# A graph network's passes: the sums into windows one step later

## The chip, the cores and the metric

The kernel runs on one core of a Trainium2 chip. The metric is the device time of one execution in microseconds (us), taken as the median of repeated runs.

## The reference

Three message passes over a graph, a layer norm, one graph transformer layer, another layer norm. 50000 nodes with 128 features, 50000 edges, everything in f32; the edges come sorted by their target `dst`. One pass is:

```python
for _ in range(3):
    e = jnp.concatenate([h[src], h[dst]], axis=-1)
    e = jax.nn.relu(e @ Wm1 + bm1)                     # 256 -> 256
    e = e @ Wm2 + bm2                                  # 256 -> 128
    m = jax.ops.segment_sum(e, dst, num_segments=n_nodes)
    h = jax.nn.relu(jnp.concatenate([h, m], axis=-1) @ Wn + bn)
```

The transformer layer gathers keys, queries and values by the same edges, weighs the values by a clipped exponential per head, sums them by `dst`, and goes on with two batch norms and a feed-forward block.

## The kernel before

The stages run one after the other: `setup`, `start_sums`, then `pass_messages` three times with `update_nodes` between them, `finish_messages`, `attend`, `finish_attention`, `feed_forward`, `finish_output`. The change touches the three passes and, through one shared function and one table, `setup` and `attend`.

A pass works through the edges in 98 steps of 512 edges, four streams (tiles j = 0 to 3) of 128 edges each. Since the edges are sorted by target, the 128 targets of a tile lie in a window of 1, 2, 2 or 3 chunks of 128 rows (`SPANS`), eight chunks in all. A step n has a number b = n mod 2 that says which of two buffers it uses.

What a step does, engine by engine:

- POOL issues four indirect DMAs that gather the source rows (L668), and four DMAs that add window sums into the table in DRAM (L736). In its queue the gathers of step n+3 stand ahead of the adds of step n. The adds of a step wait until the sums are copied (`result_ready`) and until all four adds of the step before have landed (`wait_for_scatters`).
- SP issues the load of the offsets (L778), the four loads of the target windows (L770) and, in the first pass alone, a store of zeros (L919).
- PE (TensorE) runs `first_layer` (L953 on the sources, L957 on the targets), transposes the next step's gathered sources (L943), picks the next step's targets out of the windows with one-hot matrices (L1011), runs `second_layer` (L967), and sums the messages into their windows with one-hot matrices (`sum_windows`, L1025).
- DVE (VectorE) computes half of the hidden layer (`second_hidden`, L1127), adds the bias to the messages (L1139), copies the picked targets (L1132, in the first pass L1134), and builds the one-hot matrices: `find_spread` (L815) for the sums, `find_target_rows` (L804) for the picks.
- ACT (ScalarE) computes the other half of the hidden layer (L1065), copies the transposed sources (L1056), the next row numbers (L1060) and the window sums out of PSUM (L1084).

The engines are ordered by semaphores alone; each engine's own order is written out by hand. For PE it is

```python
first_layer(i, b)
if not last:
    turn_sources(*then)
    pick_targets(*then, [0])
second_layer(i, b)
if not last:
    pick_targets(*then, [1, 2, 3])
sum_windows(i, b)
```

where `then` is the next step. `second_layer` waits for both halves of the hidden layer; `sum_windows` waits for the messages, for its one-hot matrix and until ACT has copied the sums before. There is one buffer of messages, two of nearly everything else.

`attend` has the same frame (gathers, windows, adds by the same functions, L804 and L815 too), with other matmuls between, and its adds are 136 columns wide.

Of the kernel before, what the change touches and what calls it, by code (L numbers as in the profile page):

```python
# [30 lines left out]
I32 = mybir.dt.int32  # L31
# [4 lines left out]
P = 128  # L36
# [33 lines left out]
def chunks_of(j):  # L70

    return slice(FIRST[j], FIRST[j] + SPANS[j])
# [8 lines left out]
def loop(eng, first, end):  # L81

    if end > first:
        yield first
    if end > first + 1:
        with eng.Fori(first + 1, end) as i:  # L86
            yield i
# [7 lines left out]
class Graph:  # L95


    def __init__(self, nc, ctx, args):
# [43 lines left out]
        def dram(name, shape, dt=F32):  # L142
            return nc.dram_tensor(name, shape, dt)
# [8 lines left out]
        self.x1_table = dram("x1_table", (self.NP, D))  # L152
        self.turned_table = dram("turned_table", (self.BLOCKS * P, BLOCK))

        self.offset_table = dram("offset_table", (self.EP,), I32)
        self.base_table = dram("base_table", (self.GROUPS * TILES,), I32)

        def sb(name, shape, dt=F32):
# [35 lines left out]
def setup(g):  # L194
# [3 lines left out]
    with ExitStack() as ctx:  # L198
        def sb(name, shape, dt=F32):
            return ctx.enter_context(nc.sbuf_tensor(name, shape, dt))  # L200
# [15 lines left out]
        base_rows = sb("base_rows", [P, TILES])  # L216
        base_rows_i = sb("base_rows_i", [P, TILES], I32)
        offsets = sb("offsets", [P, GROUP])
        offsets_i = sb("offsets_i", [P, GROUP], I32)
        beyond = sb("beyond", [P, GROUP])  # L220
        outside = sb("outside", [P, GROUP])
        outside_real = sb("outside_real", [P, GROUP])
# [61 lines left out]
        @block.sync  # L284
        def _(sp):

            sp.wait_ge(filled, 2)
            for k, ends in enumerate((g.src, g.dst)):
                sp.dma_start(edge_rows[0:G, k, 0:3 * P].rearrange("g (j q) -> g j q", q=P),
                             ends[0:3 * g.QUARTER].rearrange("(j g q) -> g j q", j=3, q=P)  # L290
                             ).then_inc(ends_loaded, 16)
                sp.dma_start(edge_rows[0:G - 2, k, 3 * P:GROUP],
                             ends[3 * g.QUARTER:g.E - g.TAIL_EDGES].rearrange("(g q) -> g q", q=P)
                             ).then_inc(ends_loaded, 16)
                sp.dma_start(edge_rows[G - 2:G - 1, k, 3 * P:3 * P + g.TAIL_EDGES],
                             ends[g.E - g.TAIL_EDGES:g.E].rearrange("(g q) -> g q", g=1)
                             ).then_inc(ends_loaded, 16)

            sp.wait_ge(offsets_ready, 2)
            gate(g, sp)  # L300
            sp.dma_start(g.offset_table.rearrange("(g e) -> g e", e=GROUP), offsets_i[0:G, :]
                         ).then_inc(offsets_written, 16)
            sp.wait_ge(bases_ready, 2)
            gate(g, sp)
            sp.dma_start(g.base_table.rearrange("(g j) -> g j", j=TILES), base_rows_i[0:G, :]
                         ).then_inc(bases_written, 16)
            sp.wait_ge(bases_written, 16)
            gate(g, sp)
            sp.dma_start(g.bases[:, :], g.base_table.rearrange("(a t) -> a t", a=1)).then_inc(bases_loaded, 16)
            sp.wait_ge(offsets_written, 16)  # L310
            sp.wait_ge(bases_loaded, 16)
# [53 lines left out]
        def _(dve):  # L365
# [14 lines left out]
                              base_rows[0:G, :].unsqueeze(2).broadcast_to([G, TILES, P]),  # L380
                              ALU.subtract).then_inc(offsets_ready, 1)
            dve.wait_ge(offsets_ready, 1)
            dve.tensor_copy(offsets_i[0:G, :], offsets[0:G, :]).then_inc(offsets_ready, 1)

            for j in range(TILES):
                cols = slice(j * P, (j + 1) * P)
# [424 lines left out]
def find_spread(g, s, dve, runs, i, b, spread, combined):  # L811

    combined()
    for j in range(TILES):
        last = dve.tensor_tensor(spread[b][:, chunks_of(j), :].rearrange("p c q -> p (c q)"),  # L815
                                 g.window_col[:, chunks_of(j), :].rearrange("p c q -> p (c q)"),
                                 g.offset_col[:, bass.ds(i * 2 + b, 1), j:j + 1].rearrange("p a t -> p (a t)")
                                 .broadcast_to([P, SPANS[j] * P]),
                                 ALU.is_equal)
    last.then_inc(s["spread_ready"][b], 1)  # L820


# [23 lines left out]
def pass_messages(g, s, k, table, zeros=None):  # L846
# [5 lines left out]
    with ExitStack() as ctx:  # L852
        def sb(name, shape, dt=F32):
            return ctx.enter_context(nc.sbuf_tensor(f"{name}_m{k}", shape, dt))
# [6 lines left out]
        targets_to = [sb(f"targets_to{b}", [P, TILES], I32) for b in range(2)]  # L861
        turned = [sb(f"turned{e}", [P, GROUP]) for e in range(2)]
        hidden = [sb(f"hidden{m}", [P, GROUP]) for m in range(2)]
        messages = sb("messages", [P, TILES, D])
        result = [sb(f"result{b}", [P, TILES, D]) for b in range(2)]
        offsets = [sb(f"offsets{b}", [P, GROUP], I32) for b in range(2)]
        same = [sb(f"same{b}", [P, TILES, P]) for b in range(2)]
        ps_turn = [ps(f"ps_turn{e}") for e in range(2)]
        ps_hidden = [ps(f"ps_hidden{m}") for m in range(2)]
# [70 lines left out]
        def _(pe):  # L940
# [30 lines left out]
            def combine(i, b):  # L971
                n = (i + runs) * 2 + b
                pe.wait_ge(s["messages_ready"], n + 1)
                pe.wait_ge(s["same_ready"][b], i + runs + 1)

                pe.wait_ge(s["result_ready"][1 - b], i + runs + b)
                for j in range(TILES):
                    mm = pe.matmul(ps_sum[0][:, j * D:(j + 1) * D], same[b][:, j, :], messages[:, j, :],
                                   start=True, stop=True)
                mm.then_inc(s["combined"], 1)  # L980

# [34 lines left out]
            def sum_windows(i, b):  # L1016
                n = (i + runs) * 2 + b
                pe.wait_ge(s["messages_ready"], n + 1)
                pe.wait_ge(s["spread_ready"][b], i + runs + 1)

                pe.wait_ge(s["result_ready"][1 - b], i + runs + b)
                for j in halves[0] + halves[1]:
                    u, at = place_of(j)
                    for c in range(SPANS[j]):
                        mm = pe.matmul(ps_sum[u][:, (at + c) * D:(at + c + 1) * D], spread[b][:, FIRST[j] + c, :],  # L1025
                                       messages[:, j, :], start=True, stop=True)
                mm.then_inc(s["combined"], 1)

            def windowed(pe):

                def step(i, b, last):
                    then = (i + b, 1 - b)
                    first_layer(i, b)
                    if not last:
                        turn_sources(*then)
                        pick_targets(*then, [0])
                    second_layer(i, b)
                    if not last:
                        pick_targets(*then, [1, 2, 3])
                    sum_windows(i, b)  # L1040

                turn_sources(0, 0)
                pick_targets(0, 0, [0, 1, 2, 3])
                for i in loop(pe, 0, PAIRS - 1):
                    step(i, 0, False)
                    step(i, 1, False)
                step(PAIRS - 1, 0, False)
                step(PAIRS - 1, 1, True)

            in_its_form(g, pe, general, windowed)  # L1050

# [1 line left out]
        def _(act):  # L1053
# [25 lines left out]
            def copy_window_sums(i, b):  # L1079

                wait_for_scatters(s, act, b, i + runs)
                act.wait_ge(s["combined"], (i + runs) * 2 + b + 1)
                for u in range(2):
                    last = act.copy(window_sums[b][:, 4 * u:4 * u + 4, :].rearrange("p c f -> p (c f)"),  # L1084
                                    ps_sum[u][:, :])
                last.then_inc(s["result_ready"][b], 1)
# [11 lines left out]
            def windowed(act):  # L1098
                def after_picks(i, b):
                    if FETCHED:  # L1100
                        act.wait_ge(s["target_rows_picked"][b], i + runs + 1)
                    next_numbers(i, b)

                def step(i, b, last):
                    first_hidden(i, b)
                    if not last:
                        copy_sources(i + b, 1 - b)
                        after_picks(i + b, 1 - b)
                    copy_window_sums(i, b)

                copy_sources(0, 0)
                after_picks(0, 0)
                for i in loop(act, 0, PAIRS - 1):
                    step(i, 0, False)
                    step(i, 1, False)
                step(PAIRS - 1, 0, False)
                step(PAIRS - 1, 1, True)

            for b in range(2):
                act.copy(numbers[b][:, :], g.gather_rows[:, b, :]).then_inc(s["numbers_ready"][b], 1)  # L1120
# [3 lines left out]
        def _(dve):  # L1124
# [11 lines left out]

            def add_bias(i, b):
                dve.wait_ge(s["messages_summed"], (i + runs) * 2 + b + 1)
                dve.tensor_tensor(messages[:, :, :], ps_msg[:, :].rearrange("p (j c) -> p j c", c=D),  # L1139
                                  g.bm2n_all[:, :].unsqueeze(1).broadcast_to([P, TILES, D]),  # L1140
                                  ALU.add).then_inc(s["messages_ready"], 1)

# [166 lines left out]
def attend(g, s):  # L1309
# [4 lines left out]
    with ExitStack() as ctx:  # L1314
# [19 lines left out]
        messages = [sb(f"messages{b}", [P, TILES, AT]) for b in range(2)]  # L1334
        unused = sb("unused", [P, 1])
        result = [sb(f"result{b}", [P, TILES, AT]) for b in range(2)]
        offsets = [sb(f"offsets{b}", [P, GROUP], I32) for b in range(2)]
        same = [sb(f"same{b}", [P, TILES, P]) for b in range(2)]
        windows = [sb(f"windows{b}", [P, CHUNKS, D]) for b in range(2)]
        target_row = [sb(f"target_row{b}", [P, CHUNKS, P]) for b in range(2)]  # L1340
# [868 lines left out]
```

## Time and profile before

| what | value |
| --- | --- |
| runs, median of 3 | 5544.91 us (5533.15 to 5552.64) |
| profiled execution, its own time | 5540.06 us |
| its span on the core | 5538.5 us |
| mean granted TensorE clock | 0.935 |
| busy share of PE, DVE, ACT, POOL | 85%, 54%, 33%, 58% |

In the rows below, times are microseconds from the span's start unless marked ns. PE is TensorE's matmuls, PEld its weight loads, and a name ending in q is an engine's own queue. An f32 matmul of the source shows as two instructions, so a tile set of eight shows as sixteen. The end of a matmul is modelled, so what counts on PE is the distance between starts. The words in brackets are the idle time just before the piece and what ended it; "issue" means that the profile shows nothing it waited for. A row by stage gives the stretch, its length, the busy time and count of PE, PEld, DVE, ACT and POOL, then the granted clock, the mean busy share of the 16 DMA engines and GB/s.

### The profile page before, as it was taken

The numbers are of one execution on the slowest core, as the hardware profiler recorded it, in microseconds if no ns is written. First come the engines' busy times: TensorE is split into PE (matmuls) and PEld (weight loads), VectorE is DVE, ScalarE is ACT, GpSimd is POOL, SyncE is SP. The second block draws the span as 40 slices with busy tenths as digits, with TensorE's granted clock in tenths as the row PEclk, the third lists the DMA queues.
The fourth block names the chain that finished last, engine by engine and source line by source line (L and its number), as shares of the span: only waits on it lengthen the run. The fifth ranks groups of instructions, "written<-read, shape, count | busy, mean of one in ns | idle before, by whom it ended". The sixth has DMA issues, their size and how long they took to land. (4 is left out here: it accounts for less than half of the span.)

```text
span 5538.5 us, 119790 instructions
## 1 busy us (share of the span) xinstructions
PE 4693.3 (85%) x30208; PEld 3767.4 (68%) x30208; DVE 3015.3 (54%) x8277; ACT 1844.0 (33%) x3788; POOL 3223.4 (58%) x3430
## 2 busy tenths in 40 slices
PE   7799999977999999888999999107999997989943
PEld 7677777766777777676777777007888886854432
DVE  4345445533454445334554454675777675755577
ACT  2222222222222222232222222573444443223378
POOL 1488888832888888516888887116888886000001
PEclk9999999999999999999999999558999999999955
DMA  8788888877887888696778877787999998740357
GB/s 279 216 190 191 190 192 190 192 204 259 162 163 162 162 163 162 140 313 164 163 161 162 163 162 156 251 309 179 200 203 201 199 198 166 259 166 0 106 186 249
DMA packets 730867, 1043.10 MB, mean 188 GB/s; under 512 B 99257, under 2 KB 553366, under 8 KB 730806
## 3 DMA queue, kind: packets, MB, share of 16 engines
q0 software_dynamic: 315568, 455.80, 41.5%
q1 hardware_dynamic: 411862, 585.50, 36.3%
q10 hardware_dynamic: 3376, 1.12, 0.1%
q8 instruction: 23, 0.38, 0.0%
q14 instruction: 38, 0.31, 0.0%
HBM read 660.90 MB, written 381.12 MB: 188 GB/s over the span
## 5 line engine op out<-in xcount | busy, mean ns | idle before, releaser
L736 POOL DMA_DIRECT2D sums<-window_sums_m x1176 | 1080.2, 1396 | 245.6 <-issue 135.1
L668 POOL DMA_INDIRECT gathered_m<-sums,numbers_m x784 | 808.7, 1031 | 262.4 <-issue 239.4
L1084 ACT COPY window_sums_m<-ps_sum_m 128x512 f32<-128x512 f32 x588 | 315.6, 589 | 1537.4 <-PE ps_sum_m L1025 1537.4
L967 PE MATMUL ps_msg_m<-Wm2n_sb,hidden_m 128*128 128x128 f32 x4704 | 594.7, 280 | 70.0 <-issue 70.0
L967 PEld LDWEIGHTS ps_msg_m<-Wm2n_sb,hidden_m 128*128 128x128 f32 x4704 | 547.2, 191 | 119.3 <-issue 114.3
L1011 PE MATMUL ps_turn_m<-target_row_m,windows_m 128*128 128x128 f32 x4704 | 625.8, 276 | 0.0
L1011 PEld LDWEIGHTS ps_turn_m<-target_row_m,windows_m 128*128 128x128 f32 x4704 | 576.8, 193 | 0.0
L1025 PE MATMUL ps_sum_m<-messages_m,spread_m 128*128 128x128 f32 x4704 | 573.6, 275 | 2.4 <-DVE messages_m L1139 2.4
L953 PE MATMUL ps_hidden_m<-turned_m,Wm_sb 128*128 128x512 f32 x1176 | 553.8, 593 | 0.0
L957 PE MATMUL ps_hidden_m<-turned_m,Wm_sb 128*128 128x512 f32 x1176 | 552.6, 592 | 0.0
L1025 PEld LDWEIGHTS ps_sum_m<-messages_m,spread_m 128*128 128x128 f32 x4704 | 548.9, 192 | 2.9 <-DVE messages_m L1139 2.9
L1139 DVE TENSOR_TENSOR messages_m<-ps_msg_m,bm2n_all 128x512 f32<-128x512 f32 x294 | 203.3, 692 | 635.6 <-PE ps_msg_m L967 635.6
L1127 DVE TENSOR_SCALAR hidden_m<-ps_hidden_m,bm_col 128x512 f32<-128x512 f32 x294 | 221.0, 752 | 547.1 <-PE ps_hidden_m L957 547.1
L668 POOL DMA_INDIRECT gathered_t<-x_table,numbers_t x392 | 417.9, 1066 | 136.5 <-issue 116.4
L668 POOL DMA_INDIRECT gathered_m<-in_x_dram,numbers_m x392 | 403.5, 1029 | 137.1 <-issue 122.1
L804 DVE TENSOR_SCALAR target_row_m<-offsets_m,window_row 128x128 f32<-128x128 int32 (+1 forms) x1764 | 423.1, 331 | 46.9 <-DMA offsets_m<-offset_table 46.9
L815 DVE TENSOR_TENSOR spread_m<-window_col,offset_col 128x256 f32<-128x256 f32 (+2 forms) x1176 | 418.4, 418 | 0.0
L957 PEld LDWEIGHTS ps_hidden_m<-turned_m,Wm_sb 128*128 128x128 f32 x1176 | 223.4, 190 | 281.2 <-issue 281.2
L736 POOL DMA_DIRECT2D attn_sums<-window_sums_t x392 | 363.2, 1452 | 29.9 <-DMA attn_sums<-window_sums_t 19.7
L1065 ACT ACTIVATE hidden_m<-ps_hidden_m,bm_col 128x512 f32<-128x512 f32 x294 | 202.3, 688 | 431.8 <-PE ps_hidden_m L957 431.8
L1421 PE MATMUL ps_turn_t<-ident,edges_in_t 128*128 128x128 f32 x392 | 59.3, 274 | 281.9 <-DMA edges_in_t<-in_edge_attr_dram 281.9
L953 PEld LDWEIGHTS ps_hidden_m<-turned_m,Wm_sb 128*128 128x128 f32 x1176 | 201.5, 192 | 140.8 <-issue 140.8
(168 smaller groups left out, 7495.0 us busy)
## 6 DMA issues: line engine op xcount, KB each, us to landing
offsets_m<-offset_table SPq DMA_DIRECT2D x294, 256.0 KB
sums<-window_sums_m POOLq DMA_DIRECT2D x588, 128.0 KB
sums<-window_sums_m POOLq DMA_DIRECT2D x294, 192.0 KB
sums_in_u<-sums SPq DMA_DIRECT2D x98, 512.0 KB, 4.4
sums<-new_sums_u POOLq DMA_DIRECT2D x98, 512.0 KB, 4.6
windows_m<-sums SPq DMA_DIRECT2D x392, 128.0 KB
windows_m<-sums SPq DMA_DIRECT2D x196, 192.0 KB
attn_sums<-zeros SPq DMA_DIRECT2D x99, 272.0 KB, 3.1
```

Source lines behind the costliest of these rows:

```text
L668: pool.indirect_dma_start(out=into, out_offset=None, in_=table, in_offset=bass.IndirectOffsetOnAxis(ap=index, axis=0)).then_inc(s["gathere ...
L736: pool.dma_start(window_of(table, bases[j], j), rows_in, accum_op=ALU.add).then_inc(s["scattered"][b][j], 16)
L804: last = dve.tensor_scalar(target_row[b][:, at:at + n * span, :].rearrange("p (n c) q -> p n c q", c=span)[:, :, c, :], offsets[b][:, some ...
L815: last = dve.tensor_tensor(spread[b][:, chunks_of(j), :].rearrange("p c q -> p (c q)"), g.window_col[:, chunks_of(j), :].rearrange("p c q ...
L953: pe.matmul(ps_hidden[m][:, :], g.Wm1_sb[:, 0, m * D:(m + 1) * D], turned[0][:, :], start=True, stop=False)
L957: pe.matmul(ps_hidden[m][:, :], g.Wm1_sb[:, 1, m * D:(m + 1) * D], turned[1][:, :], start=False, stop=True).then_inc(s["hidden_summed"][m], 1)
L967: mm = pe.matmul(ps_msg[:, j * D:(j + 1) * D], hidden[m][:, j * P:(j + 1) * P], g.Wm2n_sb[:, m, :], start=(m == 0), stop=(m == 1))
L1011: mm = pe.matmul(to, windows[b][:, FIRST[j] + c, :], target_row[b][:, FIRST[j] + c, :], start=(c == 0), stop=(c == SPANS[j] - 1))
L1025: mm = pe.matmul(ps_sum[u][:, (at + c) * D:(at + c + 1) * D], spread[b][:, FIRST[j] + c, :], messages[:, j, :], start=True, stop=True)
L1084: last = act.copy(window_sums[b][:, 4 * u:4 * u + 4, :].rearrange("p c f -> p (c f)"), ps_sum[u][:, :])
L1127: dve.tensor_scalar(hidden[1][:, :], ps_hidden[1][:, :], g.bm1_col[:, 1:2], 0.0, ALU.add, ALU.max).then_inc(s["hidden_ready"][1], 1)
L1139: dve.tensor_tensor(messages[:, :, :], ps_msg[:, :].rearrange("p (j c) -> p j c", c=D), g.bm2n_all[:, :].unsqueeze(1).broadcast_to([P, TIL ...
```

## The change

Three things. In the passes, `sum_windows` and ACT's copy of its result work on the step before, and PE does them between the transposes of the next sources and the second layer; all picks of the next step then stand behind the second layer. The messages get a second buffer, chosen by the step's number. The first step has no sums ahead of its second layer, and the last step's sums stand behind the loop. In `find_spread`, which `attend` uses as well, a tensor_tensor against a broadcast column becomes a tensor_scalar with that column as its scalar. The table of offsets is kept as f32 and not as int32, which takes one conversion out of `setup` and changes the input type of L804.

```diff
-        self.offset_table = dram("offset_table", (self.EP,), I32)
+        self.offset_table = dram("offset_table", (self.EP,))
...
-            dve.tensor_copy(offsets_i[0:G, :], offsets[0:G, :]).then_inc(offsets_ready, 1)
...
     for j in range(TILES):
-        last = dve.tensor_tensor(spread[b][:, chunks_of(j), :].rearrange("p c q -> p (c q)"),
+        last = dve.tensor_scalar(spread[b][:, chunks_of(j), :].rearrange("p c q -> p (c q)"),
                                  g.window_col[:, chunks_of(j), :].rearrange("p c q -> p (c q)"),
-                                 g.offset_col[:, bass.ds(i * 2 + b, 1), j:j + 1].rearrange("p a t -> p (a t)")
-                                 .broadcast_to([P, SPANS[j] * P]),
-                                 ALU.is_equal)
+                                 g.offset_col[:, bass.ds(i * 2 + b, 1), j:j + 1].rearrange("p a t -> p (a t)"),
+                                 None, ALU.is_equal)
...
-        messages = sb("messages", [P, TILES, D])
+        messages = [sb(f"messages{b}", [P, TILES, D]) for b in range(2)]
...
-                def step(i, b, last):
-                    then = (i + b, 1 - b)
+                def step(i, b, first, last):
+                    then, before = (i + b, 1 - b), (i - 1 + b, 1 - b)
                     first_layer(i, b)
                     if not last:
                         turn_sources(*then)
-                        pick_targets(*then, [0])
+                    if not first:
+                        sum_windows(*before)
                     second_layer(i, b)
                     if not last:
-                        pick_targets(*then, [1, 2, 3])
-                    sum_windows(i, b)
+                        pick_targets(*then, [0, 1, 2, 3])
...
-                step(PAIRS - 1, 1, True)
+                step(PAIRS - 1, 1, False, True)
+                sum_windows(PAIRS - 1, 1)
...
-                def step(i, b, last):
+                def step(i, b, first, last):
                     first_hidden(i, b)
                     if not last:
                         copy_sources(i + b, 1 - b)
                         after_picks(i + b, 1 - b)
-                    copy_window_sums(i, b)
+                    if not first:
+                        copy_window_sums(i - 1 + b, 1 - b)
```

## Rows read from the trace of the kernel before

**Rows 1.** Busy time by stage: first pass, second pass, attend.
```profile
300.00:1100.00 800.00, 780.88 (x4938) 604.45 (x4936) 398.91 (x1075) 202.51 (x414) 643.80 (x662) 1.00 0.89 191
1400.00:2300.00 900.00, 878.52 (x5571) 681.69 (x5570) 446.93 (x1203) 226.40 (x464) 723.58 (x741) 1.00 0.81 162
...
3800.00:4640.00 840.00, 765.22 (x5759) 722.00 (x5759) 593.25 (x1536) 354.63 (x765) 719.80 (x721) 0.99 0.96 201
```

**Rows 2.** Line L953 in the second pass, count, ns min/median/max, first and last start.
```profile
L953 PE MATMUL ps_hidden_m<-turned_m,Wm_sb x392: 592/592/984, 1369.3 to 2311.9; 128*128 128x512 f32 x196
```

**Rows 3.** Timeline of PE over one step of the second pass: start, us, what.
```profile
2009.89 1.88 PE L953 MATMUL ps_hidden_m<-turned_m,Wm_sb 128*128 128x512 f32 x4
...
2013.33 0.60 PE L943 MATMUL ps_turn_m<-ident,gathered_m 128*128 128x128 f32 x4
...
2014.38 2.02 PE L967 MATMUL ps_msg_m<-Wm2n_sb,hidden_m 128*128 128x128 f32 x16 [0.23 <-issue]
...
2017.80 1.95 PE L1025 MATMUL ps_sum_m<-messages_m,spread_m 128*128 128x128 f32 x16
...
2019.59 1.88 PE L953 MATMUL ps_hidden_m<-turned_m,Wm_sb 128*128 128x512 f32 x4
```

**Rows 4.** Timeline of DVE, ACT and SP in the same step.
```profile
2013.53 0.75 DVE L1127 TENSOR_SCALAR hidden_m<-ps_hidden_m,bm_col 128x512 f32<-128x512 f32 x1 [1.84 <-PE ps_hidden_m L957]
...
2018.61 1.42 DVE L815 TENSOR_TENSOR spread_m<-window_col,offset_col 128x128 f32<-128x128 f32 x4
...
2018.97 3.83 SPq L770 DMA_DIRECT2D windows_m<-sums  x4
...
2019.87 1.07 ACT L1084 COPY window_sums_m<-ps_sum_m 128x512 f32<-128x512 f32 x2 [5.22 <-PE ps_sum_m L1025]
2019.95 1.47 DVE L804 TENSOR_SCALAR target_row_m<-offsets_m,window_row 128x128 f32<-128x128 int32 x6
```

**Rows 5.** Timeline of POOL in that step: adds, gathers, next adds.
```profile
2012.20 3.69 POOL L736 DMA_DIRECT2D sums<-window_sums_m  x4 [0.94 <-ACT window_sums_m L1084]
...
2016.18 1.06 POOL L668 DMA_INDIRECT gathered_m<-sums,numbers_m  x1 [0.30 <-issue]
...
2018.85 1.20 POOL L668 DMA_INDIRECT gathered_m<-sums,numbers_m  x1 [0.31 <-issue]
...
2020.35 0.95 POOL L668 DMA_INDIRECT gathered_m<-sums,numbers_m  x1 [0.30 <-issue]
...
2021.73 3.68 POOL L736 DMA_DIRECT2D sums<-window_sums_m  x4 [0.42 <-issue]
```

**Rows 6.** Start of the second pass: a last gather and the first transposes.
```profile
1360.90 0.94 POOL L668 DMA_INDIRECT gathered_m<-sums,numbers_m  x1 [0.30 <-issue]
...
1364.99 1.11 PE L943 MATMUL ps_turn_m<-ident,gathered_m 128*128 128x128 f32 x4 [18.16 <-DMA gathered_m<-sums,numbers_m]
```

**Rows 7.** Timeline of POOL's adds in two steps of the first pass.
```profile
603.58 3.69 POOL L736 DMA_DIRECT2D sums<-window_sums_m  x4 [0.61 <-issue]
...
613.06 3.68 POOL L736 DMA_DIRECT2D sums<-window_sums_m  x4 [0.39 <-issue]
```

**Rows 8.** SP's DMA queue in 604.5:610.5, then 599.3:605.3: packets, MB, share of engines.
```profile
q1 hardware_dynamic: 445, 0.75, 49.2%
...
q1 hardware_dynamic: 534, 0.48, 29.2%
```

**Rows 9.** Line L1446 of attend: count, ns, first and last start; sixteen a step.
```profile
L1446 PE MATMUL ps_target_t<-target_row_t,windows_t x1568: 275/275/553, 3762.7 to 4664.6; 128*128 128x128 f32 x196
```

**Rows 10.** End of the first pass: last first layer and last adds.
```profile
1153.82 1.88 PE L953 MATMUL ps_hidden_m<-turned_m,Wm_sb 128*128 128x512 f32 x4
...
1165.12 3.56 POOL L736 DMA_DIRECT2D sums<-window_sums_m  x4 [5.72 <-ACT window_sums_m L1084]
```

**Rows 11.** Groups by line and form: count, busy us, mean ns of one, idle before.
```profile
L815 DVE TENSOR_TENSOR spread_m<-window_col,offset_col 128x256 f32<-128x256 f32 x588 | 221.8, 419 | 0.0
...
L804 DVE TENSOR_SCALAR target_row_m<-offsets_m,window_row 128x256 f32<-128x256 int32 x588 | 181.9, 350 | 0.0
```

More of the change, by code:

```diff
@@ L218, in setup @@
         offsets = sb("offsets", [P, GROUP])
-        offsets_i = sb("offsets_i", [P, GROUP], I32)
         beyond = sb("beyond", [P, GROUP])
@@ L297, in _ @@
                              ).then_inc(ends_loaded, 16)
-            sp.wait_ge(offsets_ready, 2)
+            sp.wait_ge(offsets_ready, 1)
             gate(g, sp)
-            sp.dma_start(g.offset_table.rearrange("(g e) -> g e", e=GROUP), offsets_i[0:G, :]
+            sp.dma_start(g.offset_table.rearrange("(g e) -> g e", e=GROUP), offsets[0:G, :]
                          ).then_inc(offsets_written, 16)
@@ L863, in pass_messages @@
         hidden = [sb(f"hidden{m}", [P, GROUP]) for m in range(2)]
-        messages = sb("messages", [P, TILES, D])
+        messages = [sb(f"messages{b}", [P, TILES, D]) for b in range(2)]
         result = [sb(f"result{b}", [P, TILES, D]) for b in range(2)]
-        offsets = [sb(f"offsets{b}", [P, GROUP], I32) for b in range(2)]
+        offsets = [sb(f"offsets{b}", [P, GROUP]) for b in range(2)]
         same = [sb(f"same{b}", [P, TILES, P]) for b in range(2)]
@@ L977, in combine @@
                 for j in range(TILES):
-                    mm = pe.matmul(ps_sum[0][:, j * D:(j + 1) * D], same[b][:, j, :], messages[:, j, :],
+                    mm = pe.matmul(ps_sum[0][:, j * D:(j + 1) * D], same[b][:, j, :], messages[b][:, j, :],
                                    start=True, stop=True)
@@ L1025, in sum_windows @@
                         mm = pe.matmul(ps_sum[u][:, (at + c) * D:(at + c + 1) * D], spread[b][:, FIRST[j] + c, :],
-                                       messages[:, j, :], start=True, stop=True)
+                                       messages[b][:, j, :], start=True, stop=True)
                 mm.then_inc(s["combined"], 1)
             def windowed(pe):
-                def step(i, b, last):
-                    then = (i + b, 1 - b)
+                def step(i, b, first, last):
+                    then, before = (i + b, 1 - b), (i - 1 + b, 1 - b)
                     first_layer(i, b)
@@ L1035, in step @@
                         turn_sources(*then)
-                        pick_targets(*then, [0])
+                    if not first:
+                        sum_windows(*before)
                     second_layer(i, b)
                     if not last:
-                        pick_targets(*then, [1, 2, 3])
-                    sum_windows(i, b)
+                        pick_targets(*then, [0, 1, 2, 3])
                 turn_sources(0, 0)
                 pick_targets(0, 0, [0, 1, 2, 3])
[L1044 to L1047, printed above, removed]
-                step(PAIRS - 1, 1, True)
+                step(0, 0, True, False)
+                step(0, 1, False, False)
+                for i in loop(pe, 1, PAIRS - 1):
+                    step(i, 0, False, False)
+                    step(i, 1, False, False)
+                step(PAIRS - 1, 0, False, False)
+                step(PAIRS - 1, 1, False, True)
+                sum_windows(PAIRS - 1, 1)
             in_its_form(g, pe, general, windowed)
@@ L1108, in step @@
                         after_picks(i + b, 1 - b)
-                    copy_window_sums(i, b)
+                    if not first:
+                        copy_window_sums(i - 1 + b, 1 - b)
                 copy_sources(0, 0)
                 after_picks(0, 0)
[L1113 to L1117, printed above, removed]
+                step(0, 0, True, False)
+                step(0, 1, False, False)
+                for i in loop(act, 1, PAIRS - 1):
+                    step(i, 0, False, False)
+                    step(i, 1, False, False)
+                step(PAIRS - 1, 0, False, False)
+                step(PAIRS - 1, 1, False, True)
+                copy_window_sums(PAIRS - 1, 1)
             for b in range(2):
@@ L1138, in add_bias @@
                 dve.wait_ge(s["messages_summed"], (i + runs) * 2 + b + 1)
-                dve.tensor_tensor(messages[:, :, :], ps_msg[:, :].rearrange("p (j c) -> p j c", c=D),
+                dve.tensor_tensor(messages[b][:, :, :], ps_msg[:, :].rearrange("p (j c) -> p j c", c=D),
                                   g.bm2n_all[:, :].unsqueeze(1).broadcast_to([P, TILES, D]),
@@ L1336, in attend @@
         result = [sb(f"result{b}", [P, TILES, AT]) for b in range(2)]
-        offsets = [sb(f"offsets{b}", [P, GROUP], I32) for b in range(2)]
+        offsets = [sb(f"offsets{b}", [P, GROUP]) for b in range(2)]
         same = [sb(f"same{b}", [P, TILES, P]) for b in range(2)]
```

## The prediction

> **What bounds the kernel now.** First the busy time by stage [rows 1]: in a pass PE is busy 97% of the time at a granted clock of 1.00, POOL 80%, the DMA engines 89% in the first pass and 81% in the second; in attend the DMA engines are at 96%. So the passes look like PE's, and attend does not. Next, is a pass even? L953 has four instructions a step, 392 in 98 steps [rows 2]; the first of the last step is 3 x 0.43 = 1.29 before the last start, so a step takes (2310.6 - 1369.3) / 97 = 9.70 us, and the one step of the timeline takes 2019.59 - 2009.89 = 9.70 too [rows 3]. A mean that equals a single step means that nothing irregular (a DMA, POOL) holds PE. The three passes are 3 x 98 such steps.
>
> Then PE's starts in one step [rows 3]. Sixteen sums take 19.59 - 17.80 = 1.79, 0.112 each. From the first layer to the transposes it is 3.44. From the transposes to the second layer it is 1.05, in which four transposes and the two picks of tile 0 fill 6 x 0.11 = 0.66: 0.39 is empty. From the second layer to the sums thirty instructions need 3.36 and take 3.42. So 0.45 us of each step are a hole, and it stands before the second layer. What ends it is DVE: its half of the hidden layer runs from 2013.53 to 2014.28 [rows 4], and the second layer starts 0.10 later. Without the hole a step is 3.44 + 52 x 0.112 = 9.26, or 9.70 - 0.45 = 9.25.
>
> **The change, part by part.** *Sums moved.* No matmul is added or taken away. Behind the transposes PE now has 1.79 us of sums that depend on the step before; the picks of tile 0 (0.22) leave that place. DVE's half is ready 14.28 - 13.33 = 0.95 after the transposes begin, and PE reaches the second layer 0.44 + 1.79 = 2.23 after: the hole goes, with 1.28 to spare. Gain 0.45 a step; from the other side it is 0, if another wait comes in its place. I look for one:
>
> - The messages of the step before were ready a whole layer earlier; their one-hot matrix (L815) is built in the step before. ACT's copy of the sums before last is some 9 us old.
> - The picks now end right before the first layer. DVE must copy the picked targets before L957. In the old step the picks end at 17.80 and DVE is past the copy by 18.61, when L815 starts [rows 4]: 0.81. L957 comes 1.72 (half the first layer) after the picks: 0.9 to spare. Behind the copy DVE does L815 and L804 (1.42 and 1.47), done some 3.9 after the picks, when L957's result is due at 3.64: a quarter of a microsecond late at most, out of the 1.28 above.
> - SP's window loads are issued 1.17 after the picks end, in the middle of the step before; they have more than a step to land.
> - POOL. Adds start 21.73 - 17.80 = 3.93 after PE begins the sums [rows 3, 5]. Now they start 3.44 + 0.44 + 3.93 = 7.81 into the next step, take 3.69, then 0.29, then the four gathers 5.12 (16.18 to 21.30): 16.91. What those gathers bring is transposed at 2 x 9.25 + 3.44 = 21.94: 5.03 left. Before, the same sum gave 32.54 - 20.94 = 11.6. The landing of a gather was at most 1364.99 - 1361.84 = 3.15 [rows 6]. So 1.9 us are left: POOL may jitter, it may not be slower than PE for long.
> - POOL's own round is 3.69 + 0.29 + 5.12 = 9.10 [rows 5], under 9.25 by 0.15. PE stays the bound, barely.
> - The ring of adds: a step's adds wait until those before have landed. In the first pass the adds stand 613.06 - 603.58 = 9.48 apart, closer than PE's 9.70, with POOL idle 0.39 before them [rows 7]; the sums are not what holds them there, so this is the ring's own pace, and 9.48 is over 9.25. What slows a landing is SP's queue: 49.2% of the engines just behind those adds [rows 8]. In the new order adds start 9.25 - 7.81 = 1.44 before a first layer instead of 2.31 after it, and SP's loads, which follow the picks, move 1.79 the other way: together 5.5 us. The window 5.2 earlier has 29.2% [rows 8]. So the ring should get faster than 9.48.
> - The load on the DMA engines in the first pass becomes 0.89 x 9.70 / 9.25 = 0.93. Attend, with the same gathers, adds and windows, does 96% at (4664.6 - 15 x 0.112 - 3762.7) / 97 = 9.28 a step [rows 1, 9].
>
> I take 9.25 for the second and third pass, and for the first, between 9.25 and 9.48, 9.35.
>
> *Ends.* The first step has no sums: its second layer comes 4.49 in, as now, then 32 x 0.112 = 3.58: 8.1, so 1.6 less. At the end the last adds now start 1165.12 - 1153.82 = 11.30 after the last first layer [rows 10]. After the change the last but one start at 3.44 + 3.93 = 7.4, and the last ones must wait for their landing: between 12.0 (own sums, 0.74 later than now) and 7.4 + 9.48 = 16.9. I take 14.0: 2.7 lost a pass.
>
> *tensor_scalar in L815.* For 256 elements tensor_tensor takes 419 ns, L804's tensor_scalar 350 [rows 11]; four ops save some 0.1 to 0.3 us a step on an engine with room: nothing. It may still act on POOL. A gather that runs under L815 takes 1.20, one under L804 0.95 [rows 4, 5]. If a tensor_scalar disturbs as little as L804, POOL's round falls by up to 0.25; attend could gain up to 98 x 0.25 = 25 us, but its DMA engines are at 96%. I count 0 there and keep -25 for the range.
>
> Here the Trainium skill speaks against the change: "SBUF — State Buffer", section "Who interferes with whom", says that DVE in a 2-port mode and GpSimd exclude each other for a whole instruction, and that f32 tensor_scalar can enter such a mode while tensor_tensor cannot. By that rule L804 should already stop the gathers, and the row with 0.95 does not agree; the rule would make the new L815 one more such block, which is rival C at its full price.
>
> *f32 offsets.* L804 reads four bytes either way; I take no difference. One conversion less in the setup is under 1 us.
>
> Sum, against the profiled execution's own 5540.06: second and third pass 96 x 0.45 + 1.6 - 2.7 = 42.1 each, first pass 96 x 0.35 - 1.1 = 32.5, together 116.7: 5423. The median of the runs is 4.9 higher and their spread 20, so I leave it there.
>
> **Rivals.** *A: POOL and the ring take over.* All three passes run at the ring's 9.48: 288 x 0.22 - 3.3 = 60 saved, 5480. For it: margins of 0.15 (round) and 0.23 (ring). Against: the shift of 5.5 us into quieter traffic.
>
> *B: nothing moves.* The gathers become late (1.9 us of slack) or the first layer waits for the copied targets, and the hole only changes place: 5540. Against: each slack above is positive.
>
> *C: slower.* The new L815 holds POOL back. It decides once POOL's round grows from 9.10 past 9.70, by 0.6. If half of L815's 1.42 blocks POOL, the round is 9.81: 288 x 0.11 = 32 lost in the passes, and attend, where POOL's round is within 0.2 of the 9.28, loses up to 98 x 0.7 = 69: 5640. If all of it blocks, the round is 10.52, and 288 x 0.82 + 98 x 1.4 = 373 give 5915. Against: the gather under L804. For: nothing yet shows adds under a tensor_scalar, and in the new order L815 falls on the adds.
>
> **How the numbers follow.** Forecast 0.62 (own range 5400 to 5445), A 0.22, B 0.07, C 0.09. The range 5390 to 5500 takes in the forecast with attend's gain and A, and leaves out B and C. Differences of 0.3% (17 us) are what a measurement of this kernel can tell. Faster: forecast and A, 0.84; same 0.07; slower 0.09.
>
> **What would show it.** PE: L967 follows L1025 without idle time, and L953 repeats at 9.25 in the second and third pass. POOL: adds 9.25 apart, their idle time put to ACT's copy; where it is put to a DMA, the ring has taken over, first in the first pass. If gathers or adds grow beyond 1.2 or 3.8 under L815, C is at work. If PE's transposes wait for gathered rows, the slack was overrated. The prediction is wrong if the hole reappears elsewhere on PE, or if attend moves by more than 25 us.

## The result and the profile after

The changed kernel takes 5404.66 us (median of 4 runs, 5393.5 to 5408.04) against 5542.76 (5533.15 to 5552.64): ratio 0.9747, 95% interval 0.9725 to 0.977. Forecast were 5423 and a range of 5390 to 5500. The profiled execution took 5393.5, its span fell from 5538.5 to 5391.9, by 146.6, where the sum of the parts had said 116.7.

Busy time by stage, as [rows 1]: first pass, second pass, attend (stretch, its length, then PE, weight loads, DVE, ACT, POOL, clock, DMA share, GB/s).

```profile
300.00:1100.00 800.00, 800.00 (x5208) 630.48 (x5207) 391.64 (x1125) 212.47 (x435) 673.33 (x694) 1.00 0.97 201
1380.00:2200.00 820.00, 820.00 (x5328) 645.36 (x5327) 400.64 (x1157) 216.65 (x444) 693.45 (x711) 1.00 0.87 170
...
3700.00:4500.00 800.00, 742.80 (x5614) 703.42 (x5613) 554.62 (x1486) 344.89 (x744) 674.63 (x699) 0.99 0.96 204
```

PE shows no empty time in these stretches: 800.00 of 800 and 820.00 of 820, at the same clock as before (the ends of matmuls are modelled, but the distances between starts, below, say the same). What bounds a pass now is PE's own instructions.

The first layer's first half (L950, was L953) in each of the three passes, and the line of attend that [rows 9] shows: count, ns min/median/max, first and last start.

```profile
L950 PE MATMUL ps_hidden_m<-turned_m,Wm_sb x392: 592/592/595, 215.8 to 1111.5; 128*128 128x512 f32 x196
...
L950 PE MATMUL ps_hidden_m<-turned_m,Wm_sb x392: 592/592/637, 1328.2 to 2224.0; 128*128 128x512 f32 x196
...
L950 PE MATMUL ps_hidden_m<-turned_m,Wm_sb x392: 592/592/1061, 2443.3 to 3339.6; 128*128 128x512 f32 x196
...
L1450 PE MATMUL ps_target_t<-target_row_t,windows_t x1568: 274/275/554, 3632.6 to 4519.9; 128*128 128x128 f32 x196
```

The three passes last 895.7, 895.8 and 896.3 from first to last start, against 942.6 in [rows 2]. With the shorter first step left out, a step is 9.23 in all three, where it was 9.70. Attend went from 9.28 to (4519.9 - 15 x 0.112 - 3632.6) / 97 = 9.13.

PE over one step of the second pass, as [rows 3] (start, us, what).

```profile
1908.78 1.88 PE L950 MATMUL ps_hidden_m<-turned_m,Wm_sb 128*128 128x512 f32 x4
...
1912.22 0.60 PE L940 MATMUL ps_turn_m<-ident,gathered_m 128*128 128x128 f32 x4
1912.65 1.95 PE L1022 MATMUL ps_sum_m<-messages_m,spread_m 128*128 128x128 f32 x16
1914.44 1.95 PE L964 MATMUL ps_msg_m<-Wm2n_sb,hidden_m 128*128 128x128 f32 x16
1916.23 1.95 PE L1008 MATMUL ps_turn_m<-target_row_m,windows_m 128*128 128x128 f32 x16
1918.01 1.88 PE L950 MATMUL ps_hidden_m<-turned_m,Wm_sb 128*128 128x512 f32 x4
```

No row has idle time in brackets. From start to start: 3.44, 0.43, 1.79, 1.79, 1.78, together 9.23.

DVE and POOL in the same step, as [rows 4, 5].

```profile
1909.59 1.13 DVE L813 TENSOR_SCALAR spread_m<-window_col,offset_col 128x128 f32<-128x128 f32 x4
1910.64 1.39 DVE L802 TENSOR_SCALAR target_row_m<-offsets_m,window_row 128x128 f32<-128x128 f32 x6
1912.42 0.75 DVE L1131 TENSOR_SCALAR hidden_m<-ps_hidden_m,bm_col 128x512 f32<-128x512 f32 x1 [0.39 <-PE ps_hidden_m L954]
...
1907.44 3.83 POOL L734 DMA_DIRECT2D sums<-window_sums_m  x4 [0.25 <-issue]
1911.57 1.06 POOL L666 DMA_INDIRECT gathered_m<-sums,numbers_m  x1 [0.30 <-issue]
...
1915.48 0.94 POOL L666 DMA_INDIRECT gathered_m<-sums,numbers_m  x1 [0.30 <-DMA sums<-window_sums_m]
1916.58 3.91 POOL L734 DMA_DIRECT2D sums<-window_sums_m  x4 [0.16 <-issue]
```

DVE's half of the hidden layer ends at 1913.17 and the second layer starts at 1914.44: 1.27 to spare, 1.28 were forecast. POOL is the engine that comes nearest to PE's step: its idle time ahead of the adds is down to 0.16 to 0.25, and the adds, 3.69 before, now take 3.83 and 3.91, with L813 beside them.

The first pass, as [rows 7, 8]: two rounds of adds, and SP's queue in six microseconds that begin 0.96 after the first of them (0.92 in [rows 8]).

```profile
610.74 3.68 POOL L734 DMA_DIRECT2D sums<-window_sums_m  x4 [0.64 <-issue]
...
619.59 3.83 POOL L734 DMA_DIRECT2D sums<-window_sums_m  x4
...
q1 hardware_dynamic: 335, 0.26, 14.5%
```

Here the adds stand 8.85 apart, 9.23 in the mean, and SP's share behind them fell from 49.2% to 14.5%. Worked out over some 85 steps of the first pass from the issues and the landings in the traces, the last add of a step lands 4.09 after its issue ends (median); before, it was 5.09.

The end of the first pass, as [rows 10].

```profile
1110.23 1.88 PE L950 MATMUL ps_hidden_m<-turned_m,Wm_sb 128*128 128x512 f32 x4
...
1125.38 3.56 POOL L734 DMA_DIRECT2D sums<-window_sums_m  x4 [4.35 <-DMA sums<-window_sums_m]
```

The last adds begin 15.15 after the last first layer (11.30 before) and wait for the landing of those before them.

Where the 146.6 went, from the first starts of the stages: passes -46.4, -46.8, -45.9 (their shorter first step is in it); the stretches behind them +2.5, +4.0, -0.3; attend -14.7; ahead of the passes +2.9; after attend -1.8.

### The profile page after: what moved, and what is told of

Read it like the earlier page. It is cut to its first block and busy times, and to the rows that moved or that the text cites. A ratio compares the mean times of both kernels' runs of the same rounds, so it can differ in the third digit from the quotient of the medians.

```text
span 5391.9 us, 120161 instructions
## 1 busy us (share of the span) xinstructions
PE 4622.9 (86%) x30208; PEld 3748.1 (70%) x30208; DVE 2898.6 (54%) x8276; ACT 1843.0 (34%) x3788; POOL 3193.6 (59%) x3430
## 5 line engine op out<-in xcount | busy, mean ns | idle before, releaser
L734 POOL DMA_DIRECT2D sums<-window_sums_m x1176 | 1126.2, 1445 | 124.4 <-issue 54.7
L666 POOL DMA_INDIRECT gathered_m<-sums,numbers_m x784 | 773.8, 987 | 260.7 <-issue 233.8
L1008 PE MATMUL ps_turn_m<-target_row_m,windows_m 128*128 128x128 f32 x4704 | 578.0, 276 | 0.0
L964 PE MATMUL ps_msg_m<-Wm2n_sb,hidden_m 128*128 128x128 f32 x4704 | 573.5, 275 | 1.4 <-issue 1.4
L950 PE MATMUL ps_hidden_m<-turned_m,Wm_sb 128*128 128x512 f32 x1176 | 553.9, 593 | 0.0
L1008 PEld LDWEIGHTS ps_turn_m<-target_row_m,windows_m 128*128 128x128 f32 x4704 | 553.7, 193 | 0.0
L666 POOL DMA_INDIRECT gathered_t<-x_table,numbers_t x392 | 394.0, 1005 | 136.5 <-issue 117.5
L666 POOL DMA_INDIRECT gathered_m<-in_x_dram,numbers_m x392 | 387.6, 989 | 136.3 <-issue 121.8
L802 DVE TENSOR_SCALAR target_row_m<-offsets_m,window_row 128x128 f32<-128x128 f32 (+1 forms) x1764 | 412.5, 303 | 46.0 <-DMA offsets_m<-offset_table 46.0
L813 DVE TENSOR_SCALAR spread_m<-window_col,offset_col 128x256 f32<-128x256 f32 (+2 forms) x1176 | 335.0, 354 | 0.0
L950 PEld LDWEIGHTS ps_hidden_m<-turned_m,Wm_sb 128*128 128x128 f32 x1176 | 201.5, 192 | 140.8 <-issue 140.8
L940 PEld LDWEIGHTS ps_turn_m<-ident,gathered_m 128*128 128x128 f32 x1176 | 147.6, 142 | 215.6 <-issue 152.9
```

The source lines that it names most:

```text
L666: pool.indirect_dma_start(out=into, out_offset=None, in_=table, in_offset=bass.IndirectOffsetOnAxis(ap=index, axis=0)).then_inc(s["gathere ...
L734: pool.dma_start(window_of(table, bases[j], j), rows_in, accum_op=ALU.add).then_inc(s["scattered"][b][j], 16)
L802: last = dve.tensor_scalar(target_row[b][:, at:at + n * span, :].rearrange("p (n c) q -> p n c q", c=span)[:, :, c, :], offsets[b][:, some ...
L813: last = dve.tensor_scalar(spread[b][:, chunks_of(j), :].rearrange("p c q -> p (c q)"), g.window_col[:, chunks_of(j), :].rearrange("p c q ...
L950: pe.matmul(ps_hidden[m][:, :], g.Wm1_sb[:, 0, m * D:(m + 1) * D], turned[0][:, :], start=True, stop=False)
L964: mm = pe.matmul(ps_msg[:, j * D:(j + 1) * D], hidden[m][:, j * P:(j + 1) * P], g.Wm2n_sb[:, m, :], start=(m == 0), stop=(m == 1))
```

## The experiments

**The order alone.** The changed kernel with L813 as tensor_tensor and int32 offsets again; only the sums' place and the second buffer differ from the kernel before. Against that kernel, PE's order, shortened:

```
 first_layer; turn_sources(then)
-pick_targets(then, [0]);       second_layer; pick_targets(then, [1, 2, 3]); sum_windows(this)
+sum_windows(the step before);  second_layer; pick_targets(then, [0, 1, 2, 3])
```

> Only the sums one step later and the messages in two buffers; tensor_tensor in find_spread and int32 offsets as before. Theory (the hole on PE, nothing else): all three passes at 9.22 us a step as in the changed kernel, attend at its old 9.28: of the 146.6 us that the profiled execution lost, 14.6 in attend are missing, so about 130 below the kernel before, 5413 (5400 to 5425). Rival S (tensor_scalar is needed to keep POOL's round under PE's step): the first pass at 9.48 or more, adds waiting for a DMA: some 60 to 105 below, 5440 to 5480. Rival none of it is the order: 5528 or more.

Measured: 5424.09, ratio 0.9782 (0.9766 to 0.9798). All three passes at 9.23, attend 9.32. The gain in the passes is the order's; the first pass comes to 9.23 without tensor_scalar, so rival S fails.

**tensor_scalar alone.**

```
-last = dve.tensor_tensor(spread..., g.window_col..., g.offset_col....broadcast_to([P, SPANS[j] * P]), ALU.is_equal)
+last = dve.tensor_scalar(spread..., g.window_col..., g.offset_col..., None, ALU.is_equal)
```

> Only find_spread by tensor_scalar. Theory: the passes stay at 9.70 a step (the hole is PE's), gathers in the passes fall from 5.05 to about 4.87 a step without moving the time, attend falls from 9.28 to 9.13: 15 below the kernel before, 5528 (5518 to 5535). Rival S (POOL held the passes): passes shorter by the 0.18 of the gathers, 3 x 97 x 0.18 = 52 more, 5476. Rival C (the new op holds POOL back): gathers over 5.05 a step, attend over 9.28, 5550 or more.

Measured: 5526.54, ratio 0.9973 (0.9959 to 0.9987). Passes 9.70, attend 9.12. In attend four gathers take 4.94 instead of 5.19 a step, and the step is 0.16 shorter. In the passes they fell as well (5.05 to 4.89 in the mean), and the step did not: POOL did not hold the passes.

What the two forms do to POOL is a table of four, since in the order before L815 lies beside the gathers, and in the new one beside the adds. POOL's groups (count, busy us, mean ns of one, idle before) of the kernel before, tensor_scalar alone, the order alone, and the change:

```profile
L736 POOL DMA_DIRECT2D sums<-window_sums_m x1176 | 1080.2, 1396 | 245.6 <-issue 135.1 <-ACT window_sums_m L1084 76.0 <-DMA sums<-window_sums_m 32.2
L668 POOL DMA_INDIRECT gathered_m<-sums,numbers_m x784 | 808.7, 1031 | 262.4 <-issue 239.4 <-DMA sums<-window_sums_m 14.3 <-ACT numbers_m L1060 7.8
```

```profile
L736 POOL DMA_DIRECT2D sums<-window_sums_m x1176 | 1082.1, 1398 | 288.6 <-ACT window_sums_m L1083 136.2 <-issue 91.0 <-DMA sums<-window_sums_m 59.4
L668 POOL DMA_INDIRECT gathered_m<-sums,numbers_m x784 | 776.4, 990 | 262.1 <-issue 243.2 <-DMA sums<-window_sums_m 11.3 <-ACT numbers_m L1059 7.4
```

```profile
L736 POOL DMA_DIRECT2D sums<-window_sums_m x1176 | 1085.8, 1403 | 144.9 <-issue 67.5 <-ACT window_sums_m L1087 49.1 <-DMA sums<-window_sums_m 14.1
L668 POOL DMA_INDIRECT gathered_m<-sums,numbers_m x784 | 787.4, 1004 | 262.0 <-issue 240.6 <-DMA sums<-window_sums_m 11.9 <-ACT numbers_m L1063 8.3
```

```profile
L734 POOL DMA_DIRECT2D sums<-window_sums_m x1176 | 1126.2, 1445 | 124.4 <-issue 54.7 <-ACT window_sums_m L1084 48.6 <-DMA sums<-window_sums_m 13.2
L666 POOL DMA_INDIRECT gathered_m<-sums,numbers_m x784 | 773.8, 987 | 260.7 <-issue 233.8 <-DMA sums<-window_sums_m 18.9 <-ACT numbers_m L1060 6.5
```

tensor_tensor beside the gathers: 1031 each; tensor_scalar there: 990. tensor_tensor beside the adds: 1403; tensor_scalar there: 1445. The issues of adds overlap, so their mean is longer than their share of the step: four adds take 3.73 a step in the order alone and 3.88 in the change. So tensor_tensor stretches the gathers and tensor_scalar the adds, each by 0.15 to 0.16 us a step. The split is not clean: in the order alone, 79 of the 196 first gathers of a step in the second and third pass take over 1.15 us, with L804 and the hidden layer's L1134 beside them, both tensor_scalar; in the change it is 3, in the kernel before none. So the gathers stand at 1004 there and not at 990. What decides when a tensor_scalar stretches a gather, no run here shows.

**Another filler.** The kernel before with one more tile picked ahead of the second layer; the sums stay in their own step.

```
-pick_targets(*then, [0])      ...  pick_targets(*then, [1, 2, 3])
+pick_targets(*then, [0, 1])   ...  pick_targets(*then, [2, 3])
```

> The kernel before with one edit: the picks of tiles 0 and 1 stand ahead of the second layer, not those of tile 0 alone; the sums stay in their own step. Six instead of two instructions there, 0.45 us more. Theory: the hole is only a place without work, so any 0.45 fills it: second and third pass at 9.25. In the first pass the adds and SP's loads stand to each other as before, so the ring's 9.48 holds there: (2 x 0.45 + 0.22) x 97 = 109 below, 5434 (5420 to 5445). Rival R (the ring was never a limit, its landing just filled the time there was): first pass at 9.25 too, 131 below, 5412. Rival D (the delay of the sums is what matters): 9.70, 5543.

Measured: 5409.74, ratio 0.9759 (0.9742 to 0.9775): two list entries give what the change gives. All passes at 9.25, the first too. My theory was right on the hole and wrong on the first pass, where the time is rival R's. The first layer in the second pass, (2226.8 - 1.29 - 1327.8) / 97 = 9.25 a step, then POOL in the first pass:

```profile
L953 PE MATMUL ps_hidden_m<-turned_m,Wm_sb x392: 592/592/595, 1327.8 to 2226.8; 128*128 128x512 f32 x196
...
607.29 3.71 POOL L736 DMA_DIRECT2D sums<-window_sums_m  x4
611.31 1.27 POOL L668 DMA_INDIRECT gathered_m<-in_x_dram,numbers_m  x1 [0.30 <-issue]
...
616.54 3.72 POOL L736 DMA_DIRECT2D sums<-window_sums_m  x4
```

The adds are 9.25 apart with no idle time ahead of them, so POOL runs with nothing to spare. PE still waits for nothing in this stretch, and in the second pass the gathers end 10.1 before their transposes. POOL has slipped back until its adds start 4.54 after the first layer, where it was 2.82, and there they land 4.25 after their issue instead of 5.09. So the adds did not keep the distance to SP's loads that my expectation had fixed: the run shows that the ring can give way by slipping, not that it runs at 9.25 in its old place.

**Too much ahead.** All four tiles' picks ahead of the second layer.

```
-pick_targets(*then, [0])            ...  pick_targets(*then, [1, 2, 3])
+pick_targets(*then, [0, 1, 2, 3])   ...
```

> The kernel before with all four tiles' picks ahead of the second layer, so the sums follow it at once. Theory: the hole before the second layer goes, and another opens before the sums: in the changed kernel DVE's add of the bias starts 0.19 after the last instruction of the second layer has been issued and takes 0.69, PE goes on 0.10 later, so 0.98 without work: 9.23 + 0.98 = 10.21 a step, 97 x 3 x 0.51 = 148 above the kernel before, 5691 (5650 to 5710). Rival (only the wait for the hidden half counts): 9.25 a step, 5412.

Measured: 5714.05, ratio 1.0308 (1.029 to 1.0325), a step of 10.28: 0.07 over the expected 10.21, and 4 us above the range. The rival fails. PE in one step:

```profile
1502.85 1.95 PE L967 MATMUL ps_msg_m<-Wm2n_sb,hidden_m 128*128 128x128 f32 x16
1505.58 2.05 PE L1025 MATMUL ps_sum_m<-messages_m,spread_m 128*128 128x128 f32 x16 [0.78 <-DVE messages_m L1137]
1507.47 1.88 PE L953 MATMUL ps_hidden_m<-turned_m,Wm_sb 128*128 128x512 f32 x4
```

The hole is now ahead of the sums: 2.73 from the second layer to the sums for 1.79 of work, and the sums themselves take 0.10 longer; 1.05 a step over 9.23.

**Between the two.** Tiles 0 to 2 ahead of the second layer, tile 3 behind it.

```
-pick_targets(*then, [0])         ...  pick_targets(*then, [1, 2, 3])
+pick_targets(*then, [0, 1, 2])   ...  pick_targets(*then, [3])
```

> The kernel before with the picks of tiles 0 to 2 ahead of the second layer and those of tile 3 (six instructions, 0.67) between it and the sums. Theory (the hole's size is what the wait needs less what lies in front of it): with nothing between, e4 had a step of 10.28, 1.05 over 9.23; six instructions cover 0.67 of that, 0.38 is left: 9.61 a step, 291 x 0.09 = 26 below the kernel before, ratio 0.9953. Rival (any picks left there are enough to cover DVE's add): 9.25, ratio 0.976. Rival (only the number of places with a stop counts): as before, 9.70 or more.

Measured: 5517.31, ratio 0.9948 (0.9932 to 0.9965), and (2297.4 - 1.29 - 1363.8) / 97 = 9.61 a step:

```profile
L953 PE MATMUL ps_hidden_m<-turned_m,Wm_sb x392: 592/592/595, 1363.8 to 2297.4; 128*128 128x512 f32 x196
```

Here the size of the hole is the wait less the work in front of it, to the hundredth.

**The offsets alone.**

```
-offset_table = dram("offset_table", (self.EP,), I32)
+offset_table = dram("offset_table", (self.EP,))
```

> The kernel before with the offsets kept as f32 from the setup on (no conversion to int32 there, and find_target_rows compares f32 with f32). Theory: nothing; L804 takes the same 350 ns for 256 elements, passes 9.70 and attend 9.28 a step: within 6 us of the kernel before. Rival (an int32 operand costs DVE time: in the passes the 128-element form fell from 321 to 281 ns with the change): the 128-element form at 281 here too, though with DVE off the path the time still moves by less than 10.

Measured: 5525.48 against 5527.02, ratio 1.0002 (0.9992 to 1.0011). L802's 128-element form stays at 323 ns (321 before), so its fall to 281 in the change is not the type's. The one-pick kernel above agrees: with int32 offsets it has 283 there. That the new place beside POOL's work brings the fall is likely, but not shown by itself.

**One buffer.**

```
-messages = [sb(f"messages{b}", [P, TILES, D]) for b in range(2)]
+messages = [sb("messages", [P, TILES, D])] * 2
```

> The changed kernel with the messages in one buffer again. Theory: DVE's add of the bias waits for the second layer anyway, and on PE the sums of the step before stand ahead of it, so the second buffer removes no wait: passes at 9.23, 0.975 of the kernel before, as the changed kernel. Rival (the buffer is what lets the sums lie one step back): add and sums exclude each other, at least the 0.69 of the add a step, 5405 + 291 x 0.69 = 5606.

Measured: 5383.03, ratio 0.9739 (0.9723 to 0.9756), steps 9.23. The second buffer saves no time.

**The one-pick filler with the other two edits, and the change beside it.**

> The picks of tiles 0 and 1 ahead of the second layer, and the change's other two edits (tensor_scalar, f32 offsets), but the sums in their own step and one buffer. Theory: the parts add, ratio 0.9759 x 0.9973 = 0.9733 to the kernel before, passes at 9.23 to 9.25, attend 9.13: 10 or so below the changed kernel with its later tails. Rival (the two gains are one: both only relieve POOL): 0.9759 as with the picks alone.

> The changed kernel itself, beside the other three on one chip: 0.975 of the kernel before; it is there to compare with them.

Measured: 5384.77, ratio 0.9746 (0.973 to 0.9763), and 5386.44, ratio 0.975 (0.9734 to 0.9766). Passes at 9.25 and 9.23, attend at 9.11 and 9.07. The parts add, as expected (0.9733 lies inside the interval), but the 10 us below the changed kernel did not show: it is 1.7. The two can't be told apart, and no version tried beats the change by more than the measurement can tell.

**How near POOL is.** The changed kernel with a memset on POOL ahead of each step's gathers.

```
+pool.memset(spare[:, :], 0.0)     # 128 x 64, then 128 x 512
 wait for numbers; four gathers; four adds
```

> The changed kernel with one more instruction on POOL in each step of the passes, a memset of 128x64 ahead of the gathers (nobody reads it). The setup's memset of 128x128 takes 0.20, so this one some 0.15. Theory: POOL's round is now gathers 4.87 + 0.30 + adds 3.87 = 9.04, PE's step 9.23, so 0.19 are free: the step stays at 9.23, POOL's idle time ahead of the adds shrinks to almost nothing, 0.975 of the kernel before. Rival (POOL already sets the step): 9.38, 44 more.

> The same with a memset of 128x512, some 0.5 long. Theory: POOL's round becomes 9.04 + 0.5 = 9.54 and POOL takes over: the step goes to 9.55 or a little more, 291 x 0.32 = 93 above the changed kernel, ratio 0.992; the transposes then wait for gathered rows. Rival (the adds' ring, not POOL's own round, is the next limit; the memset lies in the time in which the adds land): still 9.23, 0.975.

Measured: 5405.53, ratio 0.9747 (0.9718 to 0.9775), steps 9.23; and 5568.92, ratio 1.0039 (1.002 to 1.0059), steps of 10.05, 9.71 and 9.64. The small memset came out as expected. The large one was expected at 0.992 with a step of 9.55: PE does wait for gathered rows (52.8 us in 800 of the first pass), but the first pass loses 0.8 a step and not 0.3, the others 0.5 and 0.4. POOL's own round does not account for it. From the end of the adds to the first gather it now takes 0.71 instead of 0.30, so the round is 3.77 + 0.71 + 4.89 = 9.37 in the second pass, past PE's 9.23 and under all three steps. What POOL's adds waited for, in us, times and longest, in 800 us of the first and of the second pass:

```profile
POOL sums L734 <- DMA sums<-window_sums_m: 43.6, 34, 2.2
...
POOL sums L734 <- DMA sums<-window_sums_m: 8.4, 8, 1.3
```

In the first pass the adds now start some 3.2 after the first layer, while SP issues its window loads from 1.07 to 4.57 after it; the last add lands 5.49 after its issue, and the next adds follow 0.86 after that landing in nine steps of ten. Issue, landing and that gap make 3.73 + 5.5 + 0.86 = 10.1, the step. In the third pass it is 3.77 + 5.01 + 0.87 = 9.65, and the adds idle 0.81, 0.40 and 0.33 a step in the three passes. So the memset made POOL slower than PE, POOL slipped back until its adds lay behind SP's loads, and there the ring became the limit, in the first pass above all. In the changed kernel the adds start 1.3 ahead of a first layer, before those loads, and land 4.09 after their issue. That SP's traffic is what slows the landing rests on this agreement of places in the runs; it was not taken away by itself.

## Why the prediction was right, and where its numbers were off

- *The hole.* Right. Forecast 0.45 a step, measured 0.47 (9.70 to 9.23). It is a place without work and nothing more: another 0.45 of work fills it as well, and 0.90, taken from in front of the sums, opens a hole at the next wait.
- *The waits looked for.* Right, none came: 1.27 left ahead of the second layer (1.28), 5.02 from the end of a step's gathers to their transposes in most steps (5.03). L802 ends 0.39 before PE hands over the hidden half, where I had allowed for a quarter of a microsecond late. The 3.9 behind that was more than its terms, 0.81 + 1.42 + 1.47 = 3.70; with tensor_scalar the row is 3.25.
- *The ring in the first pass.* The term most mis-sized. I took 9.35 between 9.25 and 9.48, for a gain of 32.5 in that pass with its ends; it was 46.4 less 2.5. The 9.48 was no pace of the ring. In the first pass before, nine adds in ten began within 0.95 of the landing of those before, and still stood 9.69 apart in the mean, which is PE's step: the ring filled the time that PE left it, and the one distance of 9.48 [rows 7] was scatter (they run from 9.00 to 10.36). With the picks of tiles 0 to 2 ahead, 19 adds in 20 of the first pass follow a landing as closely, at PE's 9.61. The direction was right (SP's share behind the adds 49.2% to 14.5%, landing 5.09 to 4.09), though the prediction stated as a fact that SP's queue slows the landing, which no run isolates. The one-pick kernel, where the sums stay in their own step, comes to 9.25 as well, with POOL slipped back by 1.7. The ring is not without a limit: with the large memset it holds the first pass at 10.1.
- *The ends.* The first step lost 1.6, as forecast (9.74 to 8.14 in the first pass). For the tails 2.7 each was taken; the stretches behind the passes grew by 2.5, 4.0 and -0.3, and in two kernels on one chip (offsets alone, change again) by 1.5, 1.9 and 2.6.
- *tensor_scalar.* I counted 0 and kept 25 for the range; attend gave 14.7, tensor_scalar alone 15.3 in its profile. The working held: 0.25 a step less in the gathers, of which 0.15 reached attend's step. My reason against it, DMA engines at 96%, failed; they are at 96% after it too, with a shorter step.
- *f32 offsets.* Nothing, as forecast.
- *Rival A* (9.48 everywhere) failed in this kernel, and the large memset shows what it looks like when POOL falls behind and the ring takes over. *Rival B* failed. *Rival C* is there in small: with L813 beside them the adds take 3.88 instead of 3.72 a step (means over the second pass), beyond the 3.8 that I had set as its sign, but POOL's round stays under 9.23 (its price for a full block, 5915, is 5913 by its own terms). By the rule of the Trainium skill, "SBUF — State Buffer", section "Who interferes with whom", one of the two would stand still for the whole instruction: 1.13 us a step; the measurement, 0.16, decides. The same section says that a DVE instruction with two SBUF inputs contends with a GpSimd instruction that reads SBUF; that tensor_tensor stretches the gathers (1031 to 990 ns without it), which take their row numbers from SBUF, agrees.
- *The sum.* The profiled execution beat the forecast by 29.9 us, which are, with their ends, the first pass (11.4), the second and third (0.7 and 4.1), attend (14.7), less 1.1 in the stages around. The medians lie 138 apart and not 147, since the profiled execution was the fastest of its four.

## What to carry to other kernels

Where the bounding engine has a hole of fixed size in each step, measure it, list the waits on either side, and move in independent work that is at least as long without baring the next wait: two list entries did here what a rebuilt step did (alone they left POOL's adds at most 0.10 of idle time a step, with tensor_scalar 0.3). An interval between transfers that is seen while another engine sets the pace is not the transfers' own pace; look at where they lie to other traffic, and at what happens when the other engine slips. Ask of each part of an edit whether it removes a wait: the second buffer and the f32 offsets removed none.

## What the runs showed of the hardware

Which DVE op stretches POOL depends on what POOL does. With tensor_tensor (two SBUF inputs) beside them the four gathers of a step go from some 4.87 to 5.05, and beside the adds it leaves these at 3.73. With tensor_scalar the gathers stay near 4.9 and the adds go to 3.88; a tensor_scalar stretched gathers too in one place (79 of 196 in the order alone).

From 128 to 384 elements tensor_scalar grows from 303 to 415 ns (L813 in the change), tensor_tensor from 282 to 551 (L815 before): an element more costs the one less than half of what it costs the other.

A memset of 128x64 on POOL behind the adds' issues shows 1.6 us in the trace, yet the gather behind it starts 0.33 after the adds, where it is 0.30 without, and the step stays at 9.23. One of 128x512 shows 1.8, and the gather starts 0.71 after the adds. So the length that POOL's memset shows behind DMA issues is largely time in which these still run.
